# The sums u kept in the output, and the normalised FFN output added onto them by accumulating transfers

### What does this kernel compute?

```python
    # --- layer 0 (sandwich) ---
    x = x + _layernorm(_L0_attn_ref(_layernorm(x, axis=-1), ...), axis=-1)
    x = x + _layernorm(_L0_ffn_ref(_layernorm(x, axis=-1), ...), axis=-1)
    return x
```

### What does the change do?

u is no longer stored to a scratch in DRAM but to the output tensor itself, each 128 x 512 block at its place there (rows of 2 KB at a pitch of 16 KB, where a block of the scratch was contiguous). The 32 loads of u into `ubuf`, the tile `ubuf`, the scratch and VectorE's 32 additions are gone. GpSimd, once its weight loads are issued and all stores of u have landed, issues 32 transfers of 512 KB from the scaled parts of yA and yB to `out` with `accum_op=ALU.add`, each when ScalarE has scaled its part. The plain stores by the sync engine are gone.

```diff
--- before.py
+++ after.py
@@ -109,8 +109,6 @@
     din("ident_bf", [128, 128], BF16)
     din("ones_bf", [128, 128], BF16); din("ones32", [128, 128])
     t["out"] = nc.dram_tensor("out", [TOK, D], F32, kind="ExternalOutput").ap()
-    t["usc"] = nc.dram_tensor("usc", [8, 8, 128, HALF], F32, kind="Internal").ap()
-
     def at(name, shape, dt, key=None):
         h = nc.alloc_sbuf_tensor_at(name, shape, dt, offset=ADR[key or name])
         s[name] = h.ap()
@@ -139,7 +137,7 @@
     at("nrm", [128, 8], F32)
 
     at("yA", [128, 4, 8, HALF], F32); at("yB", [128, 4, 8, HALF], F32)
-    at("XN2", [128, 8, NMB, 128], BF16, "D"); at("ubuf", [128, 16, TOK], F32, "D")
+    at("XN2", [128, 8, NMB, 128], BF16, "D")
     at("wring", [128, WSLOTS, HALF], BF16); at("xbuf", [128, NXB, HALF], F32)
     at("bias", [128, HALF], F32)
     at("at_sb", [128, NMB, 64], BF16); at("gwt_sb", [128, NMB, 4], BF16)
@@ -255,7 +253,8 @@
         n = 8 * ob + tb
         if n >= 4:
             q.wait_ge(S(f"u_st{n % 4}"), 16 * (n // 4))
-        q.dma_start(out=t["usc"][ob, tb], in_=y_of(s, tb, ob)).then_inc(S(f"u_st{n % 4}"), 16)
+        q.dma_start(out=t["out"][tb * 128:(tb + 1) * 128, ob * HALF:(ob + 1) * HALF], in_=y_of(s, tb, ob)
+                    ).then_inc(S(f"u_st{n % 4}"), 16)
 
     q.wait_ge(S("u_sum"), 64)
     for tb in range(8):
@@ -270,27 +269,8 @@
                 q.wait_ge(S("f_rel"), 33 * ob + 8 + 3 * tb)
                 keep(ob + 1, tb)
 
-
     for i in range(4):
         q.wait_ge(S(f"u_st{i}"), 16 * 16)
-    q.wait_ge(S("f_tile"), 32)
-
-    def sums_in(n):
-        tb, part = divmod(n, 4)
-        q.dma_start(out=s["ubuf"][:, n % 16, :].rearrange("p (a f) -> p a f", f=HALF),
-                    in_=t["usc"].rearrange("o b p f -> b p o f")[tb][:, 2 * part:2 * part + 2, :]
-                    ).then_inc(S(f"z_u{n % 16}"), 16)
-
-    for n in range(16):
-        sums_in(n)
-    for n in range(32):
-        tb, part = divmod(n, 4)
-        q.wait_ge(S("z_add"), n + 1)
-        q.dma_start(out=t["out"][tb * 128:(tb + 1) * 128, part * TOK:(part + 1) * TOK],
-                    in_=z_part(s, tb, part)).then_inc(S("out"), 16)
-        if n + 16 < 32:
-            sums_in(n + 16)
-    q.wait_ge(S("out"), 16 * 32)
 
 
 def z_part(s, tb, part):
@@ -665,13 +645,6 @@
     v.tensor_tensor(s["nb"], s["mv"][:, :, 0], s["r1"], ALU.mult).then_inc(S("n_r"), 1)
     v.wait_ge(S("n_r"), 3)
     v.tensor_tensor(s["c1"], s["c1"], s["nb"], ALU.subtract).then_inc(S("n_r"), 1)
-    for n in range(32):
-        tb, part = divmod(n, 4)
-        v.wait_ge(S(f"z_u{n % 16}"), 16 * (n // 16 + 1))
-        v.wait_ge(S("z_scale"), n + 1)
-        v.tensor_tensor(z_part(s, tb, part), z_part(s, tb, part), s["ubuf"][:, n % 16, :], ALU.add
-                        ).then_inc(S("z_add"), 1)
-
 
 def ends_vector(v, s, ps, S, key, ob):
 
@@ -988,6 +961,16 @@
                         ).then_inc(S(f"f_w{i % WSLOTS}"), 16)
 
 
+    for i in range(4):
+        g.wait_ge(S(f"u_st{i}"), 16 * 16)
+    for n in range(32):
+        tb, part = divmod(n, 4)
+        g.wait_ge(S("z_scale"), n + 1)
+        g.dma_start(out=t["out"][tb * 128:(tb + 1) * 128, part * TOK:(part + 1) * TOK],
+                    in_=z_part(s, tb, part), accum_op=ALU.add).then_inc(S("out"), 16)
+    g.wait_ge(S("out"), 16 * 32)
+
+
 def build_nc():
     nc = bass.Bass("TRN2", target_bir_lowering=False)
     with ExitStack() as es:
```

### What does the profiler show before the change?

One profiled execution on the slowest core, in us unless ns is written; L12 is line 12 of the kernel. 1 busy time (PEld: TensorE's weight loads), 2 busy tenths in 40 slices (PEclk: granted clock), 3 DMA queues, 4 the chain that ended last, 5 costly groups with the idle time before them and its releaser, 6 DMA issues.

```text
span 3421.9 us, 51995 instructions; the slowest of 8 cores (3413.5 to 3421.9 us)
## 1 busy us (share of the span) xinstructions
PE 3030.5 (89%) x19786; PEld 1564.4 (46%) x19786; DVE 864.1 (25%) x1410; ACT 1440.5 (42%) x1415; POOL 454.0 (13%) x863
## 2 busy tenths in 40 slices
PE   6789988599999899999999999999999759999970
PEld 2334433244444566666666666644444344444430
DVE  4777576711100000000000000002121391111133
ACT  2233221022111799999999999930000060000013
POOL 1000000122222000000000000012223202222210
PEclk9899999899999999999999999999999958999985
DMA  9534530255555100000000000025555566666659
GB/s 152 96 50 64 83 51 0 30 71 71 72 74 73 19 2 1 1 2 1 2 2 1 2 2 2 2 38 81 78 80 78 89 183 106 116 110 112 116 114 329
DMA packets 158078, 218.55 MB, mean 64 GB/s; under 512 B 17808, under 2 KB 116752, under 8 KB 157840
## 3 DMA queue, kind: packets, MB, share of 16 engines
q0 software_dynamic: 123072, 143.74, 30.2%
q1 hardware_dynamic: 34768, 71.48, 6.4%
HBM read 325.29 MB, written 33.55 MB: 105 GB/s over the span
## 4 chain that ended last, share of the span: by engine, by line
PE 73%; DVE 10%; ACT 5%; issue 5%; DMA 4%; SPq 1%; DVEq 0%; ACTq 0%; POOL 0%; POOLq 0%
PE psmaster L456 25%; PE psmaster L393 12%; PE psmaster L364 9%; PE psmaster L342 6%; PE psmaster L344 6%; PE psmaster L366 6%; PE psmaster L470 4%; PE psmaster L472 3%; ACT probs L851 3%; DMA WKV<-wkv_l 2%; ACT xsq L903 2%; DVE psmaster L778 1%; DVE acc_q L720 1%; DVE XA L780 1%; DMA ubuf<-usc 1%
## 5 line engine op out<-in xcount | busy, mean ns | idle before, releaser
L851 ACT ACTIVATE probs<-psmaster,negc 128x1024 bf16<-128x1024 f32 x1024 | 1084.2, 1111 | 38.9 <-PE psmaster L366 34.8
L393 PEld LDWEIGHTS psmaster<-Vaug,probs 128*128 128x128 bf16 x8192 | 543.7, 97 | 261.3 <-issue 25.5
L393 PE MATMUL psmaster<-Vaug,probs 128*128 128x129 bf16 x8192 | 631.4, 220 | 18.6 <-DVE att_tm L586 18.1
L456 PE MATMUL psmaster<-wring,XN 128*128 128x512 bf16 x2048 | 454.4, 381 | 7.8 <-DVE yA L686 3.8
L456 PE MATMUL psmaster<-wring,QA 128*128 128x512 bf16 x2048 | 449.2, 381 | 8.5 <-DVE yA L686 3.9
L364 PE MATMUL psmaster<-QA,K 128*128 128x512 bf16 x1024 | 387.1, 378 | 41.4 <-issue 7.1
L342 PE MATMUL psmaster<-XA,wqbf 128*128 128x512 bf16 x1024 | 393.6, 384 | 34.1 <-DVE XA L780 34.1
L344 PE MATMUL psmaster<-XA,wqbf 128*128 128x512 bf16 x1024 | 392.9, 384 | 0.0
L366 PE MATMUL psmaster<-QA,K 128*128 128x512 bf16 x1024 | 387.5, 378 | 0.0
L974 POOL DMA_DIRECT2D wring<-wo_t x256 | 135.1, 529 | 1457.2 <-PE psmaster L456 1434.3
L456 PEld LDWEIGHTS psmaster<-wring,QA 128*128 128x128 bf16 x2048 | 198.8, 98 | 258.6 <-issue 25.0
(11 more groups left out here) (137 smaller groups left out, 2030.2 us busy)
## 6 DMA issues: line engine op xcount, KB each, us to landing
XA<-x_c POOLq DMA_DIRECT2D x64, 512.0 KB, 12.6
wqbf<-wq_l POOLq DMA_DIRECT2D x256, 128.0 KB, 3.0
wring<-wo_t POOLq DMA_DIRECT2D x256, 128.0 KB, 3.1
wring<-wf_t POOLq DMA_DIRECT2D x256, 128.0 KB, 3.1
xbuf<-x_tm SPq DMA_DIRECT2D x64, 256.0 KB, 3.0
ubuf<-usc SPq DMA_DIRECT2D x32, 512.0 KB, 14.7
WKV<-wkv_l POOLq DMA_DIRECT2D x16, 512.0 KB, 18.2
usc<-yA SPq DMA_DIRECT2D x32, 256.0 KB, 2.6
```

The source lines that it names most:

```text
L393: last = pe.matmul(ps[:, 4 + j // 3, at:at + 129], s["probs"][:, n % NPR, j * 128:(j + 1) * 128], s["Vaug"][:, h % KVH, kc, 0:129], start= ...
L456: mm = pe.matmul(ps[:, tb, :], left(kb, tb), s["wring"][0:rows, g % WSLOTS, :], start=(kb == 0), stop=(kb == per - 1), skip_group_check=True)
L851: sc.activation(s["probs"][:, n % NPR, :], flat(ps[:, sb:sb + 2, :]), AF.Exp, bias=s["negc"][:, h:h + 1], scale=SCALE).then_inc(S("a_exp"), 1)
```

### What were the times without the change?

| | |
|---|---|
| time, median of 3 runs | 3427.34 us (3426.23 to 3431.57) |
| the profiled execution's time | 3423.45 us |
| its span, slowest core | 3421.9 us (cores: 3413.5 to 3421.9) |
| PE busy | 3030.5 us, 89% |
| ACT busy | 1440.5 us, 42% |
| DVE busy | 864.1 us, 25% |
| POOL busy | 454.0 us, 13% |
| DMA, mean over the span | 218.55 MB, 64 GB/s |

### Did it help?

The edit cost 0.73% of the run time.

The changed kernel takes 3454.38 us (median of 5 runs) against 3428.85 us for the kernel before, timed on the same chip; the ratio is 1.0073, 95% interval 1.0057 to 1.0089. The change costs about 25 us. The slowest core's span grows from 3421.9 to 3453.9 us in the profiled executions. In some runs further down, half of the chip ran at a lower clock and took longer; the ratios and their intervals leave these slow runs out, so where a ratio is given it is the number to read and not the median.

The account below looks back on a forecast made before the run. The prediction took DMA transfers to bound the tail after the last matmul: start at 3327 us, 121 us of additions at 278 GB/s, about 2 us to land, an end near 3450; predicted time 3454 us, between 3426 and 3530 us.

Parts of the forecast that it names:

- The main cause: Tail after the last matmul: an addition by transfer reads scaled part and stored sum and writes the result, the same 33.5 MB.
- A tail bounded by transfers, with VectorE's additions free: After the last matmul: about 106 us belong to transfers, 33.56 MB at about 323 GB/s; VectorE's additions cost nothing.
- Nothing moves before the first scaled part, 11 us lost: Start of the tail: transfers begin at about 3327.1 us, loads before from 3315.95; at 323 GB/s the end is 11 us later.
- The rate of the additions, taken from loads that convert: 278 GB/s of input, 121 us: Tail additions: at the software queue's converting-load rate, 278 GB/s, 33.5 MB of input take 121 us, end near 3450.
- The further slowdown to 200 GB/s of input: Tail additions: the read-then-write order might slow them to 200 GB/s, 168 us, an end near 3497; called possible.
- About 2 us from the last transfer to the end: End of the tail: after the transfers, about 2 us for the last one to land.
- From an end at 3450 us to a time of 3454 us: Whole kernel: the end near 3450 us was given as a predicted time of 3454 us.
- The way to the other side, a destination read that costs nothing, 3386 us: Tail: destination read rides beside source read, only 16.8 MB count, 52 us, end near 3381, time 3386; faster given 0.15.
- The stores of u at another pitch, put at nothing: Before the tail: sums stored with another pitch lie beside matmuls that don't wait for them; nothing put on them.

### Why the prediction held

The forecast was 3454 us, 27 us above the 3427.34 us of the kernel before; 3454.38 us were measured, 25 us above the 3428.85 us of the kernel before on the same chip (ratio 1.0073). The main cause was named: the addition takes the DMA engines about as long as the load and the store that it replaces, and it can't start early. Three of the sizes were off, in opposite directions, and 4 us have no source; that all of it came within 1 us of the measured time is luck.

**The main cause.** In the kernel before, the 105 us after the last matmul are bounded by DMA transfers: 32 loads of u and 32 stores of the output, 33.56 MB. The change halves the bytes that the queues count, but not the engines' work: one 4 KB row added by a DMA engine takes 328 ns at the median, where the kernel before spent two 2 KB loads of 84 ns and one 4 KB store of 159 ns, 327 ns together. With the same 32 transfers on the same queue as plain stores, the window from first row to last landing was 50.1 us instead of 112.6, and the kernel took 3388.49 us. So the addition gives nothing back, and three losses stand alone, in the mean of the eight cores: 11.5 us of later start, 9.5 us of longer transfers and 6.6 us of a DRAIN (GpSimd's closing instruction) behind them. They make 27.6 of the 28.8 us by which the profiled spans grew.

**A tail bounded by transfers, with VectorE's additions free.** Right. With the loads of the kernel before held back by 9.8 us and nothing else changed, the profiled spans grew by 11.3 us in the mean (ratio of the times 1.0043, 1.0015 to 1.0070), while the transfers kept about their rate, 319 GB/s in the mean against 325.

**Nothing moves before the first scaled part, 11 us lost.** Right as a difference: the first row moved 2.1 us after the start of the last matmul before and 13.6 us now. The loads of u depended on nothing that the statistics compute; the additions depend on all of it. As a point in time it was a little early: the sum let transfers run from 3327 us, when the first part is scaled, but on the slowest core the first row moved at about 3329 us, after GpSimd's first issue at 3327.77 us.

**The rate of the additions, taken from loads that convert: 278 GB/s of input, 121 us.** Mis-sized. The time from the first row moved to the last landing was 112.6 us in the mean, which is 33.56 MB at 298 GB/s. The row chosen told of another operation, with 1 KB rows written, and came near by luck as much as by reason. With the additions sent to SBUF the same time was 86.1 us, 342 ns a row; onto DRAM it is 26 us more. The order of read and write is not a large fixed wait at each row: with rows of 2 KB a row took 178 ns, half of 328 and 14 more, and both kernels moved 157 GB/s from 3350 to 3410 us. The further slowdown to 200 GB/s of input that the forecast allowed for did not come.

**About 2 us from the last transfer to the end.** Wrong. It was 6.9 us, because the additions go through GpSimd, which then closed its program with a DRAIN of 6.58 us; the kernel before had that of 4.53 us beside its matmuls. With only the final wait moved to the sync engine, the DRAIN lasted until the additions had landed and 3.3 us longer, and the end came 3.5 us after the last landing. That term was missing from the sum: 4.9 us too few, and about 2 us too few for the start, against 8 us too many for the transfers in the mean of the cores (3 on the slowest, which took 117.8 us).

**From an end at 3450 us to a time of 3454 us.** The forecast gives no source for these 4 us. In the kernel before, the time (median 3427.34 us) lay 5.4 us above the profiled span of the slowest core (3421.9 us). In the changed kernel that span was 3453.9 us, 3.9 us above the sum, and the median time 3454.38 us, 0.5 us above the span. So the 4 us made up for the sum by luck.

**The way to the other side, a destination read that costs nothing, 3386 us.** It did not happen, and its price was good: with the same transfers as plain stores the kernel took 3388.49 us.

**The stores of u at another pitch, put at nothing.** Right within what the traces show: the last matmul starts at 3313.3 us in the mean of the cores before and at 3314.4 us after, and between 3311.9 and 3313.9 us in four other kernels that store u in the changed way.

The Trainium skill lists, among the compute units inside a DMA engine, one whose addition does an "elementwise reduce two streams" (page DMA: Bandwidth & Descriptors, section SDMA does more than copy). If that unit makes these additions, two streams are read for one written; the trace fits, with 328 ns against 159 to 165 ns for a plain row of 4 KB. The Trainium skill, same page, section SWDGE vs HWDGE vs iDMA, says that a transfer with addition can only be issued from GpSimd. Here the additions stand on POOL's line L969, where the plain stores stood on the sync engine's L289, and the exposed DRAIN followed from it.

What stays open: why the additions take 26 us longer onto DRAM than into SBUF, where the loads and stores of the kernel before, by an estimate of 256 x 327 ns = 84 us for each DMA engine, lose about 19. Of the 26 us, 22 are lost in the first 95% of the bytes (102.5 against 80.4 us), so it is mostly the rate and not the end. The pitch of 16 KB is not its cause: onto a copy without gaps in DRAM the first 95% took 102.6 us, and the whole 108.4 us instead of 112.6, in one run. Whether the other cores' transfers or the reading and writing of one row in DRAM cost it was not tried.

### What carries over to other kernels?

Count an accumulating transfer as a read and a write of its rows on the DMA engine, not as one: here it replaced a load, an addition and a store at no gain, since DMA was the limit. It may pay where the vector engine or the space for the loaded tile is the limit; no run here shows that. Ask which of the replaced transfers had a head start: a load that needs no result can run ahead of the computation, an addition onto its destination can't. Whatever moves the last transfers to GpSimd puts its closing DRAIN behind them; let another engine wait for them, and by the one kernel here that did so, expect about half of it back (3.3 of 6.9 us).

### What did the runs show of the hardware?

- GpSimd's DRAIN lasts until the transfers that GpSimd issued have landed: 78 to 83 us when begun at 3356 to 3361 us, with 3.3 us behind the last landing. Begun after the landing it took 6.58 us (4.78 us in the kernel with 64 smaller additions).
- GpSimd's queue took 32 additions of 128 rows of 4 KB, one every 1.13 us, without holding GpSimd up. With 64 additions of 128 rows of 2 KB the records of its issues grew to about 7 us each, overlapping, one every 0.88 us, and after 60 of them, on every core, GpSimd issued nothing for 55 to 60 us; on core 5 the rate had fallen to 18 GB/s by then: it did not run ahead of the engines by all 64. What it waited for, the trace doesn't show.
- An added row of 4 KB takes 328 ns at the median onto DRAM and 342 ns into SBUF, but the means are 435 and 346: onto DRAM three rows in four take at most 400 ns and 12% take over 700 ns, into SBUF none does.
- Additions onto DRAM ran at the same rate with rows of 4 KB, with rows of 2 KB (157 GB/s each) and onto a copy without gaps (155 GB/s), from 3350 to 3410 us.
